# An attention and LoRA block on one core: PV in three visits, the batch loop written out, and the start of the second half reordered

## The chip, the cores and the metric

One core of one Trainium2 chip runs the kernel. The metric is device microseconds of one execution.

## The reference, cut to what matters

```python
mod = (silu(c) @ wmod)                      # six vectors of 512 for each of 4 batches
h = layernorm(x) * (1 + ca) + sa            # x: 4 batches x 512 rows x 512
q, k, v = h @ Wq.T + bq, h @ Wk.T + bk, h @ Wv.T + bv      # 32 heads of 16
att = softmax(causal(q @ k.T / 4))
x = x + ga * ((att @ v) @ Wo.T + bo)
h = layernorm(x) * (1 + cb) + sb
y = h @ W_base.T + b_base                   # base product
z = h @ A.T ; alpha = softmax(log(prior + 1e-12) + h @ R.T + rb)   # 4 active experts, rank 8
x = x + gb * (y + sum_e alpha_e * 2 * (z_e @ B_e.T))
```

## The kernel before, in words

Five engines run their own lists of instructions and meet at semaphores. TensorE (PE) multiplies, VectorE (DVE) and ScalarE (ACT) read its banks, GpSimd (POOL) masks and subtracts, SyncE (SP) issues the DMAs. For accuracy a value that PE multiplies is kept as a rounded part and a remainder ("hi" and "lo"), and each product is three: hi by hi, hi by lo, lo by hi.

**First half, attention.** `phase_a` (L853) walks slots. A unit is one of four head groups of one batch (b, o) and has 12 slots k. In a slot PE computes the maxima part of the *next* unit (`pe_max_part`, L328) and the scores of this one (`pe_score_part`, L344), each for two row halves h, in one bank for each h; behind each half come projection steps (`pe_steps`, L406 for q and k, L410 for v), and at the end of a slot a visit (`pe_visit`, L470). DVE takes the row maxima (L601) and then the bank is free; ACT exponentiates the scores (L551); POOL masks the diagonal blocks once in three slots (L713). Slots with k % 3 = 0, 1, 2 have maxima of 512, 384 and 128, and 256 columns.

A group g is half a unit, two for each; its product with V (PV, `pe_pv`, L385) goes over four key blocks in the order `PV_ORDER` = 0, 3, 1, 2, with 512, 128, 384 and 256 columns for each of four heads (two groups of 16 output partitions beside each other). It sits in the visits: group 2o-1 in slots 1 and 3, group 2o in slots 7 and 9, two blocks a visit; in slots 3 and 9 PE also transposes the output (L396), in 1 and 7 the negated maxima (L368). The steps of the projections are dealt out by `pair_groups` and `spread`: v in slots 4, 5, 6, the q/k pair in slots 8, 10, 11, and 0, 2 of the next unit. A finished q/k pair is evicted in slot 3: ACT writes the hi part (L515), DVE the lo part (L637) between and after its two maxima, which frees the banks for the next pair of steps. SP then deals the rows out by DMAs (L775), and the maxima's rows (L782).

Batches 1 and 2 are one `Fori` loop over b (L859): its body runs twice, with waits against registers. Batches 0 and 3 are straight code. The last batch loads what the second half needs: `sp_gather_expert` (L1249), raw weights (L823), `sp_load_lora` (L1281, in slot 3 of the last unit), the residual rows of x (L1265).

**Second half.** `STEPS` (L878) lists the steps in order: T (transpose of the attention output, L926, from slot 2 of the last unit on), W (output product, 12 matmuls, L936, then DVE's gate, residual and layer norm, L1133 to L1100), X (transpose of the normalised rows, modulated), ZT (LoRA down product, L973), ZN (router, softmax on DVE, L1155), F (base product, L936), ZS, FL (LoRA up product, L991, then DVE's output, L1192), L (LoRA set-up, L1108). Every engine walks the same list; DVE and POOL with two W steps moved (`tiles_first`, L902). A T or X tile goes PE, ACT (L1014, L1016: bank to HF2), DVE (L1047: hi), POOL (L1203: lo). POOL also adds the gated bias to the residual (`pool_residual`, L1236; for tile 0 it multiplies GBO first) and computes rstd (L1223), from which DVE normalises (L1100).

Part of POOL's step (L1214 to L1224):

```python
if step == ("W", 0, QB - 1):
    pool_residual(pool, 1, 0)
...
for t in [step[2] - 1] * (step[2] > 0) + [QB - 1] * (step[2] == QB - 1):
    pool.wait_ge(s_ep2, QB * n + t + 1)
```

Of the kernel before, what the change touches and what calls it, by code (L numbers as in the profile page):

```python
# [25 lines left out]
KT = D // 128  # L26
# [120 lines left out]
def adaln_block_kernel(nc, x, WqT, WkT, WvT, bqkv_cols, WoT, bo, WbT, b_base, loraAT, loraBT, bias_prior, active,  # L147
# [9 lines left out]
    with ctx:  # L157
# [56 lines left out]
        ART = sb("ART", [128, KT, 128], F32R, pbs)  # L214
        fold = sb("fold", [128, 40], F32, pbs)
# [13 lines left out]
        xh_pad = sb("xh_pad", [128, 96], F32, pbs)  # L229
        GT = sb("GT", [128, 2, 2, D], F32, pbs)  # L230
        GBO = sb("GBO", [128, D], F32, pbs)

# [46 lines left out]
        s_bf = [sem("s_bf0"), sem("s_bf1")]  # L279
# [91 lines left out]
        PV_ORDER = (0, 3, 1, 2)  # L371

# [97 lines left out]
        def pe_visit(pe, b, o, k, final, first):  # L470


            if k == 1 and not first:
                pe_pv(pe, b, 2 * o - 1, PV_ORDER[:2])
            if k == 7 and o >= 0:
                pe_pv(pe, b, 2 * o, PV_ORDER[:2])
# [4 lines left out]
            if k == 3 and not first:  # L481
                pe_pv(pe, b, 2 * o - 1, PV_ORDER[2:])
                pe_out_transpose(pe, b, 2 * o - 2)
            if k == 9 and o >= 0:
                pe_pv(pe, b, 2 * o, PV_ORDER[2:])
# [180 lines left out]
        def dve_slot(dve, b, o, k, last=False):  # L666
# [29 lines left out]
            if final and k in (0, 9):  # L696
                dve_gate(dve, k // 9)
            if o == 1 and k < 2 and not last:
# [100 lines left out]
        def sp_slot(sp, b, o, k, last=False):  # L799
# [20 lines left out]
            if last and o == 2 and k in (0, 1, 3, 4):  # L820
# [4 lines left out]
                    .then_inc(s_rawl[part], 16)  # L825
            if last and o == 2 and k == 3:
# [16 lines left out]
            if final and k == 3:  # L843
                sp_load_lora(sp)
# [8 lines left out]
        def phase_a(eng, slot):  # L853
# [5 lines left out]
            with eng.Fori(1, B - 1) as b:  # L859
                for n in range(SPLIT, 4 * SLOTS + SPLIT):  # L860
                    slot(eng, b, n // SLOTS, n % SLOTS)
# [40 lines left out]
        def tiles_first(steps):  # L902
# [4 lines left out]
            steps.insert(steps.index(("ZN", 0)) + 1, ("W", 1, 3))  # L907
            return steps
# [3 lines left out]


        def pe_tile(pe, kind, n, kt):
# [9 lines left out]
            pe.wait_ge(s_bf[i % 2], i // 2)  # L924
# [83 lines left out]
        def act_tile(act, kind, n, kt):  # L1008

            i = tile_of(kind, n, kt)  # L1010
            act.wait_ge(s_tb, i + 1)
            act.wait_ge(s_bl, i - 1 if i > 1 else 0)
            if kind == "T":
                op = nc.scalar.activation(HF2[:, i % 2, :], TB[i % 2][:, :], ACT.Identity, bias=bcol[:, 2, kt:kt + 1])  # L1014
            else:
                op = nc.scalar.activation(HF2[:, i % 2, :], TB[i % 2][:, :], ACT.Identity,  # L1016
                                          scale=modT[:, 3, kt, n:n + 1], bias=modT[:, 2, kt, n:n + 1])
            op.then_inc(s_bf[i % 2], 1)
# [24 lines left out]
        def dve_tile(dve, kind, n, kt):  # L1043

            i = tile_of(kind, n, kt)
            dve.wait_ge(s_bf[i % 2], i // 2 + 1)
# [501 lines left out]
```

## Time and profile before

| | us |
|---|---|
| runs (median of 3) | 639.72 |
| lowest, highest | 635.53, 640.2 |
| the profiled execution, its own time | 635.88 |
| its span, first to last instruction | 634.1 |
| mean granted clock of TensorE, share of full | 0.928 |

In the rows below a busy time is in us, "x" counts instructions, and the square bracket of a timeline row is the idle time of that engine just before and what ended it. Attention runs to about 498 us, the second half from there (some of its steps are in the last slots). PEclk is the granted share of 2.4 GHz; its two levels are 1.2 and 2.4 GHz.

### The profile page before, as it was taken

The numbers are of one execution on the slowest core, as the hardware profiler recorded it, in microseconds if no ns is written. First come the engines' busy times: TensorE is split into PE (matmuls) and PEld (weight loads), VectorE is DVE, ScalarE is ACT, GpSimd is POOL, SyncE is SP. The second block draws the span as 40 slices with busy tenths as digits, with TensorE's granted clock in tenths as the row PEclk, the third lists the DMA queues.
The fourth block names the chain that finished last, engine by engine and source line by source line (L and its number), as shares of the span: only waits on it lengthen the run. The fifth ranks groups of instructions, "written<-read, shape, count | busy, mean of one in ns | idle before, by whom it ended". The sixth has DMA issues, their size and how long they took to land. (4 is left out here: it accounts for less than half of the span.)

```text
span 634.1 us, 13456 instructions
## 1 busy us (share of the span) xinstructions
PE 545.1 (86%) x4532; PEld 375.9 (59%) x4532; DVE 458.7 (72%) x1492; ACT 295.8 (47%) x591; POOL 218.7 (34%) x374
## 2 busy tenths in 40 slices
PE   1839888899998989996888999997889977899996
PEld 0528555566665566664555666665445666688775
DVE  4647749687888857876495877878582678888864
ACT  0510445566665556665364666666477211213120
POOL 2300103422223232211124222222197845557540
PEclk9878679899999979999797999999589989899999
DMA  6667723543855707357253437558874642323111
GB/s 220 203 84 101 93 76 54 68 66 57 107 82 118 102 18 103 63 75 110 80 71 50 68 54 102 82 63 112 290 267 113 129 127 63 112 55 116 34 67 66
DMA packets 47581, 62.14 MB, mean 98 GB/s; under 512 B 8248, under 2 KB 23928, under 8 KB 47514
## 3 DMA queue, kind: packets, MB, share of 16 engines
q1 hardware_dynamic: 47130, 60.22, 48.4%
q0 software_dynamic: 384, 1.05, 1.2%
q8 instruction: 39, 0.64, 0.5%
q14 instruction: 28, 0.23, 0.2%
HBM read 26.91 MB, written 8.66 MB: 56 GB/s over the span
## 5 line engine op out<-in xcount | busy, mean ns | idle before, releaser
L601 DVE CUSTOM_DVE_ANT_0 bank<-bank,tri 128x512 f32<-128x512 f32 (+3 forms) x512 | 242.5, 513 | 101.7 <-PE bank L328 96.3
L551 ACT ACTIVATE PR<-bank 128x512 f32<-128x512 f32 (+1 forms) x384 | 195.0, 527 | 110.3 <-PE bank L344 107.7
L713 POOL TENSOR_SCALAR_AFFINE_SELECT PR<-PR 128x256 f32<-128x256 f32 x256 | 96.0, 411 | 306.4 <-ACT PR L551 306.3
L328 PE MATMUL bank<-KS,QS 48*128 48x512 f32 (+3 forms) x512 | 157.1, 364 | 37.2 <-DVE MB L601 17.0
L344 PE MATMUL bank<-QS,KS 50*128 50x512 f32 (+3 forms) x512 | 157.1, 368 | 8.9 <-DMA QS<-MT 4.5
L328 PEld LDWEIGHTS bank<-KS,QS 48*128 48x128 f32 x512 | 90.5, 198 | 83.2 <-DVE MB L601 50.0
L406 PE MATMUL bank<-HT,WQ 64*128 64x512 f32 (+1 forms) x360 | 115.5, 427 | 6.8 <-ACT HF L528 2.6
L406 PE MATMUL bank<-HT,WK 64*128 64x512 f32 (+1 forms) x360 | 113.3, 422 | 0.5 <-DVE WK L1410 0.5
L344 PEld LDWEIGHTS bank<-QS,KS 50*128 50x128 f32 x512 | 90.1, 197 | 16.9 <-ACT PR L551 6.8
L385 PE MATMUL bank<-PR,V 128*17 128x512 f32 (+3 forms) x1024 | 86.5, 458 | 0.8 <-POOL PR L713 0.8
L406 PEld LDWEIGHTS bank<-HT,WQ 64*128 64x128 f32 (+1 forms) x360 | 64.1, 201 | 16.8 <-issue 3.4
L410 PE MATMUL bank<-WV,HT 64*128 64x256 f32 x768 | 69.2, 298 | 5.4 <-DVE KE L637 2.9
L601 DVE DVE_READ_ACCUMULATOR2_ANT MB<- 128x1 f32 x512 | 72.2, 141 | 0.0
L410 PEld LDWEIGHTS bank<-WV,HT 64*128 64x128 f32 x768 | 61.9, 199 | 8.6 <-issue 5.2
L406 PEld LDWEIGHTS bank<-HT,WK 64*128 64x128 f32 (+1 forms) x360 | 63.6, 199 | 3.0 <-DVE WK L1410 0.9
L385 PEld LDWEIGHTS bank<-PR,V 128*17 128x17 f32 x1024 | 24.3, 99 | 50.1 <-issue 45.2
L936 PE MATMUL bank<-WB,H 128*128 128x512 f32 x192 | 49.0, 406 | 0.3 <-DVE T L1192 0.3
L936 PE MATMUL bank<-WO,AT 128*128 128x512 f32 x192 | 47.1, 398 | 0.0
L936 PEld LDWEIGHTS bank<-WB,H 128*128 128x128 f32 x192 | 36.4, 194 | 8.0 <-DVE T L1192 0.5
L936 PEld LDWEIGHTS bank<-WO,AT 128*128 128x128 f32 x192 | 35.9, 191 | 7.8 <-issue 0.4
L557 ACT ACTIVATE OE<-bank 128x512 f32<-128x512 f32 x32 | 19.1, 598 | 31.3 <-PE bank L396 22.2
L1016 ACT ACTIVATE HF<-bank,modT 128x512 f32<-128x512 f32 x16 | 12.1, 776 | 38.7 <-DVE modT L1106 11.9
(132 smaller groups left out, 582.7 us busy)
## 6 DMA issues: line engine op xcount, KB each, us to landing
QS<-QE SPq DMA_DIRECT2D x92, 128.0 KB, 4.5
KS<-KE SPq DMA_DIRECT2D x92, 128.0 KB, 7.1
ao_dram<-AO SPq DMA_DIRECT2D x16, 256.0 KB, 2.3
wm_late<-in_wmod SPq DMA_DIRECT2D x8, 512.0 KB, 6.0
AON<-ao_dram SPq DMA_DIRECT2D x4, 1024.0 KB, 7.7
X<-in_x SPq DMA_DIRECT2D x16, 256.0 KB, 5.9
out<-T SPq DMA_DIRECT2D x16, 256.0 KB, 2.0
XH<-in_x SPq DMA_DIRECT2D x3, 1024.0 KB, 7.3
```

Source lines behind the costliest of these rows:

```text
L328: mm = nc.tensor.matmul(banks[h][:, off:off + n], QS[rows(h, 48), f, j, qb * 128:(qb + 1) * 128], KS[rows(h, 48), f, j, 0:n], start=True, ...
L344: mm = nc.tensor.matmul(ST[h][:, off:off + n], KS[rows(h, 50), f, j, i * 128:(i + 1) * 128], QS[rows(h, 50), f, j, 128 * i:L], start=True, ...
L385: mm = nc.tensor.matmul(PO[32 * h4:32 * h4 + VW, 128 * i:L], V[:, i, head, :], PR[:, gi, h4, BLK_OFF[i]:BLK_OFF[i] + L - 128 * i], start=( ...
L406: return nc.tensor.matmul(dst[:, :], W[wi][tile, kt, arg * 128:(arg + 1) * 128], HT[hi][tile, kt, :], start=start, stop=stop)
L410: return nc.tensor.matmul(dst[:, 0:256], HT[hi][tile, kt, tt * 128:(tt + 1) * 128], WV[wi][tile, kt, vh * 256:(vh + 1) * 256], start=start ...
L551: nc.scalar.activation(PR[:, gi, 2 * h + jj, FILL_OFF[s]:FILL_OFF[s] + n], ST[h][:, 0:n], ACT.Exp, scale=HD ** -0.5).then_inc(s_ex[h], 1)
L557: nc.scalar.activation(OE[:, :], PO[:, :], ACT.Copy).then_inc(s_oe, 1)
L601: last = nc.vector.tensor_tensor_reduce(out=banks[h][:, off:off + n], in0=banks[h][:, off:off + n], in1=tri[:, L - n:L], scale=1.0, scalar ...
L713: last = nc.gpsimd.affine_select(out=part, in_=part, compare_op=ALU.is_ge, fill=0.0, base=0, pattern=[[0, 2], [1, 128]], channel_multiplie ...
L936: mm = nc.tensor.matmul(dst[:, :], act_parts[hi][:, kt, tt * 128:(tt + 1) * 128], w_parts[wi][:, kt, :], start=(kt == 0 and n == 0), stop= ...
L1016: op = nc.scalar.activation(HF2[:, i % 2, :], TB[i % 2][:, :], ACT.Identity, scale=modT[:, 3, kt, n:n + 1], bias=modT[:, 2, kt, n:n + 1])
```

## The change

PV of a group is done in three visits in place of two: block 0 in slot 1 or 7, blocks 3 and 1 in slot 2 or 8, block 2 in slot 3 or 9. The loop over batches 1 and 2 is written out as straight code, with constants in its waits. In the second half a T tile is now ACT (hi, from the bank) and DVE (lo, from the bank and hi); an X tile is ACT twice (the exact value, then hi) and DVE (exact minus hi); POOL has no part in tiles, and a bank is free after ACT's second pass (X) or DVE's lo (T). The LoRA set-up is split: the part with ART, fold and RPB is step A in slot 1 of the last unit, the part with ZS and BT stays as step L, after ZT in the lists of DVE and POOL; the LoRA loads go from slot 3 of the last unit to slot 5 of the one before. The residual of batch 1, tile 0, comes behind the rstd on POOL. ART and fold get places of their own, with z_pad where they were.

```diff
         ZTs = sb("ZTs", [128, L], F32, pbs)
         T2 = sb("T2", [128, 2, D], F32, pbs)
-        ART = sb("ART", [128, KT, 128], F32R, pbs)
-        fold = sb("fold", [128, 40], F32, pbs)
+        z_pad = sb("z_pad", [128, KT * 128 + 40], F32, pbs)
         BT = sb("BT", [98, D], F32R, pbs)
...
         PV_ORDER = (0, 3, 1, 2)
+        PV_PARTS = {1: (0,), 2: (3, 1), 3: (2,)}
...
-            if k == 1 and not first:
-                pe_pv(pe, b, 2 * o - 1, PV_ORDER[:2])
-            if k == 7 and o >= 0:
-                pe_pv(pe, b, 2 * o, PV_ORDER[:2])
+            part = PV_PARTS.get(k % 6)
+            if part and k < 6 and not first:
+                pe_pv(pe, b, 2 * o - 1, part)
+            if part and k > 6 and o >= 0:
+                pe_pv(pe, b, 2 * o, part)
             if k == 1 and o >= 0:
                 pe_max_transpose(pe, b, 2 * o + 1)
             if k == 7 and not final:
                 pe_max_transpose(pe, b, 2 * o + 2)
             if k == 3 and not first:
-                pe_pv(pe, b, 2 * o - 1, PV_ORDER[2:])
                 pe_out_transpose(pe, b, 2 * o - 2)
-            if k == 9 and o >= 0:
-                pe_pv(pe, b, 2 * o, PV_ORDER[2:])
             if k == 9 and not first:
...
+            if final and k == 1:
+                dve_step(dve, ("A", 0))
...
+            if last and o == 2 and k == 5:
+                sp_load_lora(sp)
...
-            if final and k == 3:
-                sp_load_lora(sp)
...
-            with eng.Fori(1, B - 1) as b:
+            for b in range(1, B - 1):
                 for n in range(SPLIT, 4 * SLOTS + SPLIT):
...
+            steps.remove(("L", 0))
+            steps.insert(steps.index(("ZT", 0)) + 1, ("L", 0))
             return steps
...
-            pe.wait_ge(s_bf[i % 2], i // 2)
+            if i > 1 and TILES[i - 2][0] == "T":
+                pe.wait_ge(s_bl, i - 1)
+            elif i > 1:
+                pe.wait_ge(s_bh, i - 1)
+                pe.wait_ge(s_xf, modulated(i - 1))
...
             act.wait_ge(s_tb, i + 1)
+            if kind == "T":
+                nc.scalar.activation(AT[n % 2][0][:, kt, :], TB[i % 2][:, :], ACT.Identity, bias=bcol[:, 2, kt:kt + 1])\
+                    .then_inc(s_bh, 1)
+                return
             act.wait_ge(s_bl, i - 1 if i > 1 else 0)
-            if kind == "T":
-                op = nc.scalar.activation(HF2[:, i % 2, :], TB[i % 2][:, :], ACT.Identity, bias=bcol[:, 2, kt:kt + 1])
-            else:
-                op = nc.scalar.activation(HF2[:, i % 2, :], TB[i % 2][:, :], ACT.Identity,
-                                          scale=modT[:, 3, kt, n:n + 1], bias=modT[:, 2, kt, n:n + 1])
-            op.then_inc(s_bf[i % 2], 1)
+            nc.scalar.activation(HF2[:, i % 2, :], TB[i % 2][:, :], ACT.Identity, scale=modT[:, 3, kt, n:n + 1],
+                                 bias=modT[:, 2, kt, n:n + 1]).then_inc(s_xf, 1)
+            nc.scalar.activation(H2[n % 2][0][:, kt, :], TB[i % 2][:, :], ACT.Identity, scale=modT[:, 3, kt, n:n + 1],
+                                 bias=modT[:, 2, kt, n:n + 1]).then_inc(s_bh, 1)
 
         def act_phase_b(act):
             for step in STEPS[1:]:
...
-            dve.wait_ge(s_bf[i % 2], i // 2 + 1)
-            nc.vector.tensor_copy((AT if kind == "T" else H2)[n % 2][0][:, kt, :], HF2[:, i % 2, :]).then_inc(s_bh, 1)
+            dve.wait_ge(s_bh, i + 1)
+            if kind == "T":
+                nc.vector.scalar_tensor_tensor(AT[n % 2][1][:, kt, :], TB[i % 2][:, :], bcol[:, 2, kt:kt + 1],
+                                               AT[n % 2][0][:, kt, :].bitcast(F32), ALU.add, ALU.subtract)\
+                    .then_inc(s_bl, 1)
+            else:
+                dve.wait_ge(s_xf, modulated(i + 1))
+                nc.vector.tensor_tensor(H2[n % 2][1][:, kt, :], HF2[:, i % 2, :],
+                                        H2[n % 2][0][:, kt, :].bitcast(F32), ALU.subtract).then_inc(s_bl, 1)
...
-            if kind == "L":
-                dve.wait_ge(s_pv, 2 * NU + 1)
-                nc.vector.memset(ZS[:, :, 96:98].bitcast(F32), 1.0)
+            if kind == "A":
+                dve.wait_ge(s_lw, 7 * 16)
                 nc.vector.memset(ART[:, :, :].bitcast(F32), 0.0)
                 link(nc.vector.memset(fold[:, :], 0.0))
                 for r in range(2):
                     nc.vector.tensor_copy(fold[64 * r:64 * r + 36, 0:36], ident[64 * r:64 * r + 36, 64 * r:64 * r + 36])
-                dve.wait_ge(s_lw, 7 * 16)
                 nc.vector.tensor_scalar(RPB[:, :, 1], RPB[:, :, 1], 1e-12, None, ALU.add)
+                nc.vector.tensor_copy(ART[:, :, 0:36], ARW[:, :, :]).then_inc(s_lset, 1)
+                dve.wait_ge(s_lset, 1)
+                nc.vector.tensor_tensor(ART[:, :, 64:100], ARW[:, :, :], ART[:, :, 0:36].bitcast(F32),
+                                        ALU.subtract).then_inc(s_lset, 1)
+            if kind == "L":
+                dve.wait_ge(s_pv, 2 * NU + 1)
+                nc.vector.memset(ZS[:, :, 96:98].bitcast(F32), 1.0)
                 link(nc.vector.tensor_copy(BT[:, :], BR[:, :]))
-                nc.vector.tensor_copy(ART[:, :, 0:36], ARW[:, :, :]).then_inc(s_lset, 1)
                 dve.wait_ge(s_pc, 4)
                 nc.vector.scalar_tensor_tensor(BT[:, :], BT[:, :].bitcast(F32), losel[0:98, :], BR[:, :], ALU.mult,
                                                ALU.add).then_inc(s_btd, 1)
-                dve.wait_ge(s_lset, 1)
-                nc.vector.tensor_tensor(ART[:, :, 64:100], ARW[:, :, :], ART[:, :, 0:36].bitcast(F32),
-                                        ALU.subtract).then_inc(s_lset, 1)
...
-        def pool_tile(pool, kind, n, kt):
-            dst = (AT if kind == "T" else H2)[n % 2]
-            i = tile_of(kind, n, kt)
-            pool.wait_ge(s_bh, i + 1)
-            nc.gpsimd.tensor_tensor(dst[1][:, kt, :], HF2[:, i % 2, :], dst[0][:, kt, :].bitcast(F32), ALU.subtract)\
-                .then_inc(s_bl, 1)
-
         def pool_phase_b(pool):
...
-            if kind in "TX":
-                pool_tile(pool, kind, n, step[2])
-            if step == ("W", 0, QB - 1):
-                pool_residual(pool, 1, 0)
...
+            if step == ("W", 0, QB - 1):
+                pool_residual(pool, 1, 0)
```

## Rows read from the trace of the kernel before

**Rows 1.** Page, part 1: busy us, share of the span, instructions.

```profile
PE 545.1 (86%) x4532; PEld 375.9 (59%) x4532; DVE 458.7 (72%) x1492; ACT 295.8 (47%) x591; POOL 218.7 (34%) x374
```

**Rows 2.** Windows by unit: us, busy by engine (count), PEclk, DMA share, GB/s.

```profile
127.10:174.40 47.30, 46.15 (x476) 30.77 (x476) 38.86 (x149) 30.75 (x65) 12.35 (x35) 1.00 0.54 77
232.20:280.50 48.30, 46.99 (x476) 30.97 (x476) 38.83 (x148) 30.86 (x65) 12.05 (x34) 1.00 0.54 74
348.40:396.80 48.40, 47.09 (x475) 31.03 (x477) 39.02 (x149) 30.91 (x65) 12.27 (x35) 1.00 0.54 74
95.80:127.10 31.30, 26.61 (x248) 18.07 (x246) 25.06 (x91) 18.04 (x37) 11.80 (x21) 0.95 0.45 61
197.90:232.20 34.30, 28.40 (x248) 19.19 (x247) 25.72 (x93) 18.17 (x37) 11.95 (x22) 0.90 0.43 66
314.90:348.40 33.50, 28.06 (x247) 18.93 (x246) 25.29 (x92) 18.13 (x36) 11.65 (x21) 0.90 0.44 65
174.40:197.90 23.50, 22.92 (x236) 15.28 (x235) 19.13 (x75) 15.38 (x32) 5.86 (x16) 1.00 0.73 119
280.50:314.90 34.40, 25.72 (x236) 16.65 (x235) 19.42 (x75) 15.56 (x33) 5.91 (x18) 0.85 0.46 88
396.80:420.90 24.10, 23.12 (x238) 15.38 (x236) 19.63 (x75) 15.59 (x33) 5.97 (x18) 1.00 0.59 81
```

**Rows 3.** Waits, 294 to 306 us: waited, times, longest.

```profile
PE bank L328 <- issue: 7.7, 1, 7.7
```

**Rows 4.** Timeline of PE, 501 to 546 us.

```profile
503.13 2.35 PE L385 MATMUL bank<-PR,V 128*17 128x512 f32 x32 [0.76 <-POOL PR L713]
...
508.84 5.73 PE L936 MATMUL bank<-WO,AT 128*128 128x512 f32 x24
517.30 1.09 PE L926 MATMUL bank<-ident,XH 128*128 128x128 f32 x8 [2.74 <-DVE XH L1100]
518.99 1.94 PE L926 MATMUL bank<-ident,XH 128*128 128x128 f32 x8 [0.59 <-ACT HF L1016]
520.58 6.29 PE L936 MATMUL bank<-WO,AT 128*128 128x512 f32 x24
530.36 2.12 PE L973 MATMUL bank<-H,ART 128*128 128x512 f32 x8 [3.49 <-DVE ART L1123]
...
544.02 0.66 PE L926 MATMUL bank<-ident,XH 128*128 128x128 f32 x4 [1.83 <-DVE XH L1100]
```

**Rows 5.** Timeline of PE, unit (0,3), slots 3 and 4.

```profile
156.14 0.50 PE L328 MATMUL bank<-KS,QS 48*128 48x512 f32 x1
...
156.57 1.27 PE L385 MATMUL bank<-PR,V 128*17 128x384 f32 x16
157.77 0.66 PE L396 MATMUL bank<-ident,OE 128*128 128x128 f32 x4
...
159.06 0.86 PE L410 MATMUL bank<-WV,HT 64*128 64x256 f32 x10 [0.20 <-DVE KE L637]
```

**Rows 6.** Timeline of DVE, unit (0,3), slot 3.

```profile
156.28 0.70 DVE L601 CUSTOM_DVE_ANT_0 bank<-bank,tri 128x512 f32<-128x512 f32 x1 [0.20 <-PE bank L328]
...
158.16 0.75 DVE L637 SCALAR_TENSOR_TENSOR KE<-bank,bcol,KE 128x512 fp32r<-128x512 f32 x1
```

**Rows 7.** Timeline of PE, unit (0,1), start of slot 3.

```profile
102.21 0.50 PE L328 MATMUL bank<-KS,QS 48*128 48x512 f32 x1 [1.29 <-DVE MB L601]
```

**Rows 8.** Timeline of POOL and of DVE, 508 to 531 us.

```profile
513.43 1.28 POOL L1246 TENSOR_TENSOR X<-X,GBO 128x512 f32<-128x512 f32 x1 [5.21 <-DMA X<-in_x]
...
515.26 1.99 DVE L1100 TENSOR_SCALAR XH<-X,lnm,rstd 128x512 f32<-128x512 f32 x2 [3.32 <-POOL rstd L1223]
...
525.33 2.30 DVE L1114 COPY fold<-ident 36x36 f32<-36x36 f32 x2
```

**Rows 9.** Timeline of SP's queue and of DVE, 454 to 479 us.

```profile
454.57 0.53 SPq L823 DMA_DIRECT2D raw_late<-in_WbT  x1
464.56 1.27 SPq L782 DMA_DIRECT2D QS<-MT  x2
...
478.19 0.43 DVE L1047 CAST AT<-HF 128x512 fp32r<-128x512 f32 x1 [3.02 <-ACT HF L1014]
```

**Rows 10.** Groups by shape: the X tiles' pass on ACT.

```profile
L1016 ACT ACTIVATE HF<-bank,modT 128x512 f32<-128x512 f32 x16 | 12.1, 776 | 38.7 <-DVE modT L1106 11.9 <-POOL H L1203 11.1 <-PE bank L926 10.1
```

More of the change, by code:

```diff
@@ L228, in adaln_block_kernel @@
         losel = sb("losel", [128, 1], F32, pbs)
-        xh_pad = sb("xh_pad", [128, 96], F32, pbs)
+        fold = sb("fold", [128, 40], F32, pbs)
+        xh_pad = sb("xh_pad", [128, 56], F32, pbs)
         GT = sb("GT", [128, 2, 2, D], F32, pbs)
         GBO = sb("GBO", [128, D], F32, pbs)
+        ART = sb("ART", [128, KT, 128], F32R, pbs)
         bank = [ctx.enter_context(nc.psum_tensor(f"bank{i}", [128, 512], F32)) for i in range(8)]
@@ L278, in adaln_block_kernel @@
         s_tb, s_bh, s_bl, s_z2 = sem("s_tb"), sem("s_bh"), sem("s_bl"), sem("s_z2")
-        s_bf = [sem("s_bf0"), sem("s_bf1")]
+        s_xf = sem("s_xf")
         s_w, s_t1, s_x1, s_st2, s_ag2, s_ep2, s_rs2, s_xh2 = (sem(n) for n in (
@@ L911, in tile_of, with modulated @@
             return TILES.index((kind, n, kt))
+        def modulated(i):
+            return sum(s[0] == "X" for s in TILES[:i])
         def pe_tile(pe, kind, n, kt):
```

## The prediction, made before the change was run

> **What bounds the kernel now.** The reader starts with the busy times of the page [rows 1]: TensorE (PE) is busy 86% of the span, VectorE (DVE) 72%, the other two less than half. That is a mean over two halves with different limits, so next come the windows by stage.
>
> *First half (attention).* I cut it into its units of twelve slots at ScalarE's (ACT's) exponentials, and write unit (b,o) for head group o of batch b. In an ordinary pair of units PE is busy 46.2 to 47.1 of 47.3 to 48.4 us and DVE 39 [rows 2]: PE sets the pace, DVE has about a fifth to spare, but not in every slot. The units (b,1), which also carry the layer norm and the transposes of the next batch, take 31.3 to 34.3 us with DVE at 25 to 26. Unit (2,0), in which the loop jumps back, takes 34.4 us where its neighbour (3,0) takes 24.1. The waits of that place show why: PE stands still for 7.7 us and waits for nothing that the profile shows ("issue") [rows 3].
>
> *Second half (from about 498 us).* The timeline of PE is one dense run of products except in four places [rows 4]: 0.76 us before the last PV (waiting for GpSimd's (POOL's) mask), 2.74 us before the first X transposes, 3.49 us before the LoRA product, 1.83 us before the X transposes of batch 1. After 550 us PE hardly rests, so little is to be had there.
>
> **The loop (removed).** What it costs is read by comparing the same unit with and without it [rows 2]:
> - The jump: unit (2,0) 34.4 minus (3,0) 24.1 = 10.3 us. 7.7 of it is the standstill [rows 3]; the rest is PE at the lower of its two clock levels after it (granted 0.85 in the window, 1.00 in the other, of 2.4 GHz).
> - Ordinary pairs: 48.3 and 48.4 inside the loop, 47.3 outside: 1.0 + 1.1 = 2.1 us.
> - Units (1,1) and (2,1): 34.3 and 33.5 against 31.3 in (0,1): 5.2 us. The granted clock is 0.90 there and 0.95 in (0,1), so part is the clock's luck. I take 4.0.
> - Units (2,0) and (3,0): 24.1 against 23.5 in (1,0): 0.6 each, 1.2 us.
>
> Sum 17.6 us. Bounds: the jump alone (10.3) below, all of it (18.8) above. What could take the cover away is straight-line code that is fetched too late; batch 0 is straight-line code of the same kind and shows no such standstill in its ordinary units (46.15 of 47.3 us busy).
>
> **PV in three visits.** No matmul is added, 32 groups get one more visit each. The visit at slot 3 (blocks 1 and 2, 640 columns) starts at 156.57 and what follows it at 157.77: 1.20 us [rows 5]. By columns the new visits take 0.96 (block 0, slot 1 or 7), 0.96 (blocks 3 and 1, slot 2 or 8) and 0.48 us (block 2, slot 3 or 9). Slots 1, 3, 7 and 9 carry no projection steps; slots 2 and 8 do, and they are the ones in which DVE has least to do (two maxima of 256 columns). So a visit at the end of slot 2 keeps PE from writing slot 3's scores while DVE runs dry. In slot 3 DVE then has a chain without a hole: maximum, QE, maximum, KE, from 156.28 to 158.91 [rows 6], and PE's next projection step (L410, same banks) starts at 159.06, after an idle of 0.20 us that ends with KE [rows 5]. After the change DVE's chain starts later by 0.96 (new visit) less 0.24 (slot 1's visit is shorter), 0.72 us, and with 0.1 for the extra switch 0.8 us. PE itself gets back in slot 3 what it gave in slot 2, so it waits for KE, and the whole unit is 0.8 us later. Slots 8 and 9 have no such chain (V is evicted by ACT): only the switch, 0.1 us.
> - Ordinary units with a QE/KE eviction in slot 3: (0,2), (0,3), (1,0), (1,2), (1,3), (2,0), (2,2), (2,3), (3,0), (3,1): ten by 0.8 = 8.0 us.
> - Units (b,1), b up to 2: PE already idles 1.29 us at the end of slot 2, for DVE [rows 7]; the new visit goes into that hole. 0. Unit (0,0) and the last two have no eviction there: 0.
> - The switch in the second half of 16 units: 1.6 us.
>
> Sum: 9.6 us lost. The trace has no visit at slot 2, so the bounds are wide: below, a gain, as far as PE's idle time goes (about 1 us a pair of units, say 5 us in all); above, both halves of all 16 units late by a full visit and a switch, (0.96 + 0.1) x 32 = 34 us. I take 9.6, as the row on KE is the nearest one.
>
> The switch itself: the last score matmul of 512 columns starts at 156.14 and PV 0.43 us later [rows 5], where 24 matmuls of 512 columns take 5.73, 0.24 each [rows 4]: 0.19 us to go in. Half of it would be there for the next fill anyway, so 0.1, between 0 and 0.2. The Trainium skill (TensorEngine Tiling (Array Packing), Tiling Modes, Key Properties) says that changing the tiling mode, not just the tile, drains the engine, and speaks so against more visits; by it each extra visit pays going in and coming out, and the sum would stand at the upper figure of 0.2, 3 us later in all, the trace's 0.19 agreeing with some such price.
>
> **Second half.** Four edits act at its start.
> 1. POOL's residual for batch 1 no longer stands ahead of the two rstd. Before, POOL waits 5.21 us for the DMA of X, adds, and only then computes rstd; DVE waits 3.32 us for that and ends its two XH at 517.25 [rows 8], and PE's X transposes at 517.30 hang on them. Without that wait XH ends at 513.9, before PE's own products, which end at 514.57 (508.84 + 5.73) [rows 4]. The 2.74 us go. With POOL's tile subtractions gone its last mask is early too: 0.7 of the 0.76 us. Together 3.4. The DMA of X(1,0) still lands at 513.4 and is then needed by DVE's add for W(1,0) only, beside the X transposes.
> 2. LoRA set-up. Its memsets, two 36x36 copies (2.30 us together, from 525.33) and the casts behind them stand on DVE and hold PE's LoRA product until 530.36, an idle of 3.49 us that ends with ART [rows 4, 8]. They move to slot 1 of the last unit, where DVE is idle for 3.02 us, and their loads to an SP gap from 455.1 to 464.56 that eight DMAs at 0.63 (1.27 for two), 5.1 us, fit into [rows 9]; SP's next row transfer is not delayed. Only the BT part stays, after ZT, off the path.
> 3. Tiles. POOL's subtraction goes from each; an X tile costs ACT a second pass of 0.78 [rows 10], and its bank is free only after it. So in the first X stage PE waits for two passes, 1.55 us, per bank: some 2.5 us of waiting that was 0.59. From the first X transposes to the LoRA product it was 13.06 us (517.30 to 530.36) [rows 4]; it will be four tiles of transposes (0.55 each, from 1.09 for two), the waits of 2.5, and 24 products at the upper clock level, 5.73 where they took 6.29 after the idle: 10.4 us, so 2.6 less. The 3.49 are in that. Sum so far 6.0.
> 4. Beside a POOL that has less to do DVE is sooner at XH of batch 1: of PE's 1.83 I count 0.7; 0.5 for the stretch at the lower clock level after that idle; 0.8 for the later tiles, whose lo part no longer waits for POOL.
>
> Sum 8.0 us saved. Bounds: 3.4 (edit 1 alone) and 10 (the four idles, 8.8, and 1.2 of clock). If the cover of the LoRA set-up is gone (its loads land late), the T tiles of the last unit start late by up to its 5.0 us (525.33 to 530.36).
>
> **Sum.** Profiled execution before 635.9 us (span 634.1 and 1.8 around it): 635.9 - 17.6 + 9.6 - 8.0 = 619.9. The median of the runs shown is 639.7, with one of three at 635.5, so the profiled one is a good run; half of the difference added, I predict 622.
>
> **Rivals.**
> - *PV's third visit costs nothing.* For: DVE is busy only 39 of 48 us in a pair, and maxima could catch up. Against: the chain to KE has no hole. Then 622 - 9.6 = 612; with a gain of 5, 607. Chance 0.22.
> - *The second half gives only edit 1.* ACT's double pass, 1.55 us a tile, becomes what PE waits for in every X stage. For: four tiles come in a row at batch 0. Against: from 550 on two tiles stand beside some 3 us of products. Then 622 + 4.6 = 627, and with the loop worth its lower bound up to 634. Chance 0.16.
> - *The third visit starves DVE in both halves and pays the drain each time.* Place: end of slots 2 and 8; price 1.06 us a visit, 34 us in all: 635.9 - 17.6 + 34 - 8.0 = 644 (slower). It decides from (17.6 + 8.0) / 32 = 0.8 us a visit. The rule on tiling modes stands behind its switch part only. For: slots 2 and 8 are equally light on DVE. Against: slot 9 has no eviction, and (b,1) has the hole. Chance 0.06.
> - *The unrolled code stalls on its fetch.* If such stalls return 10 us, the loop's worth is 7: 632. Against: straight-line batch 0. Chance 0.06.
>
> **How the numbers follow.** The forecast keeps 0.50, with its own range 615 to 628. The range 607 to 634 takes in the first two rivals and the fourth and leaves out the slower one and the tails. A measurement of this kernel can tell about 1%, 6.4 us. Faster by over 1%: the forecast, the first rival, most of the second and some of the fourth, 0.86; within 1%: 0.09; slower: 0.05.
>
> **What would show it.** The unit that jumped is as long as its neighbours and PE has no 7.7 us of "issue". Ordinary units outside the old loop, (0,2) and (0,3), are 0.8 to 1.0 us longer than before (47.3 for the pair becomes about 49), with a wait of PE's L410 on KE of about 0.9 in place of 0.20; in the old loop they are as long as those. PE's X transposes follow its products without a gap, and the LoRA product has no wait for ART. I am wrong if the pair stays at 47.3 or goes beyond 51, if stalls on "issue" appear elsewhere, or if the stretch from the last PV to the first LoRA product (503.13 to 530.36) shrinks by less than 3 us.

## The result, and the profile after

The changed kernel takes 616.38 us (median of 4 runs, 610.68 to 617.06), the kernel before beside it 639.96 (4 runs, 635.53 to 641.0): ratio 0.9625, 95% interval 0.9552 to 0.9697. It is faster, by 23.6 us where 18 were forecast. The profiled execution took 616.27 us with a span of 614.5, 19.6 less than the 634.1 of before.

The page's first part, to be read against [rows 1]:

```profile
PE 538.2 (88%) x4532; PEld 365.8 (60%) x4532; DVE 456.8 (74%) x1492; ACT 306.7 (50%) x607; POOL 172.5 (28%) x342
```

PE is still the engine that sets the pace. POOL lost 46 us, the tiles' subtractions, and ACT took 11 of them for its second passes. PE's instructions are as many as before; its 7 us less go with a mean granted clock of 0.947 in place of 0.928.

*First half.* Windows of the changed kernel, cut at the same exponentials as [rows 2] (two pairs of ordinary units, two units (b,1), the unit that jumped):

```profile
127.20:176.80 49.60, 46.84 (x476) 30.05 (x476) 38.74 (x149) 30.94 (x65) 12.36 (x35) 1.00 0.53 74
232.80:282.30 49.50, 46.75 (x475) 30.11 (x475) 38.66 (x149) 30.94 (x64) 12.25 (x34) 1.00 0.55 73
...
96.20:127.20 31.00, 26.80 (x248) 17.47 (x246) 25.94 (x91) 18.19 (x36) 11.73 (x21) 0.94 0.45 62
201.40:232.80 31.40, 26.80 (x247) 18.28 (x245) 26.12 (x91) 18.17 (x37) 11.43 (x20) 0.95 0.47 71
...
282.30:306.90 24.60, 23.23 (x238) 14.96 (x236) 19.29 (x75) 15.48 (x32) 5.96 (x18) 1.00 0.70 113
```

Three things are to be seen. The pair outside the old loop went from 47.3 to 49.6 us, and PE's busy time by only 0.7 of these 2.3: the third visit mostly costs waiting. The pair in the old loop is now as long as the one outside. Unit (2,0) went from 34.4 to 24.6: no standstill. The eight units of batches 1 and 2 take 211.1 us (176.8 to 387.9) where they took 222.4 (174.4 to 396.8), though six ordinary ones among them pay for the third visit.

PE in unit (0,3) of the changed kernel, to be read against [rows 5]:

```profile
156.69 0.39 PE L408 MATMUL bank<-HT,WQ 64*128 64x512 f32 x1
157.00 1.06 PE L387 MATMUL bank<-PR,V 128*17 128x128 f32 x16
157.99 0.50 PE L329 MATMUL bank<-KS,QS 48*128 48x512 f32 x1
...
161.30 0.86 PE L412 MATMUL bank<-WV,HT 64*128 64x256 f32 x10 [1.01 <-DVE KE L637]
```

and DVE there, against [rows 6]:

```profile
158.53 0.70 DVE L601 CUSTOM_DVE_ANT_0 bank<-bank,tri 128x512 f32<-128x512 f32 x1 [1.38 <-PE bank L329]
...
160.41 0.74 DVE L637 SCALAR_TENSOR_TENSOR KE<-bank,bcol,KE 128x512 fp32r<-128x512 f32 x1
```

The new visit stands ahead of slot 3's scores. DVE runs dry for 1.38 us where it was 0.20, its chain maximum, QE, maximum, KE starts that much later, and PE then waits 1.01 us for KE where it was 0.20.

*Second half.* PE's timeline of the changed kernel, against [rows 4]:

```profile
491.46 2.35 PE L387 MATMUL bank<-PR,V 128*17 128x512 f32 x32
...
497.18 5.72 PE L948 MATMUL bank<-WO,AT 128*128 128x512 f32 x24
502.74 1.03 PE L938 MATMUL bank<-ident,XH 128*128 128x128 f32 x8
504.97 0.63 PE L938 MATMUL bank<-ident,XH 128*128 128x128 f32 x4 [1.20 <-ACT H L1031]
506.31 0.63 PE L938 MATMUL bank<-ident,XH 128*128 128x128 f32 x4 [0.71 <-ACT H L1031]
506.69 5.73 PE L948 MATMUL bank<-WO,AT 128*128 128x512 f32 x24
512.26 1.98 PE L985 MATMUL bank<-H,ART 128*128 128x512 f32 x8
...
525.75 1.08 PE L938 MATMUL bank<-ident,XH 128*128 128x128 f32 x4 [1.81 <-DVE AT L1062]
```

Three of the four idles of [rows 4] are gone from their places: none before the last PV (0.76), none before the first X transposes (2.74), none before the LoRA product (3.49). Little of the first is gained: PE now waits 0.62 us for DVE's AO at 485.43, ahead of the products before that PV, and from the last scores of the attention to the last PV it is 7.03 us (484.43 to 491.46) where it was 7.21 (495.92 to 503.13). Waits for ACT's second pass are new, 1.20 and 0.71 us. From the last PV to the LoRA product it is 20.8 us (491.46 to 512.26) where it was 27.2. The fourth idle stayed, 1.81 where it was 1.83.

### The profile page after: what moved, and what is told of

It reads as the page before. It is cut to its first block and busy times, and to the rows that moved or that the text cites. A ratio compares the mean times of both kernels' runs of the same rounds, so it can differ in the third digit from the quotient of the medians.

```text
span 614.5 us, 12646 instructions
## 1 busy us (share of the span) xinstructions
PE 538.2 (88%) x4532; PEld 365.8 (60%) x4532; DVE 456.8 (74%) x1492; ACT 306.7 (50%) x607; POOL 172.5 (28%) x342
## 5 line engine op out<-in xcount | busy, mean ns | idle before, releaser
L329 PE MATMUL bank<-KS,QS 48*128 48x512 f32 (+3 forms) x512 | 152.3, 359 | 22.3 <-DVE MB L601 12.5
L345 PE MATMUL bank<-QS,KS 50*128 50x512 f32 (+3 forms) x512 | 151.9, 361 | 7.8 <-DMA QS<-MT 4.5
L329 PEld LDWEIGHTS bank<-KS,QS 48*128 48x128 f32 x512 | 87.0, 194 | 73.6 <-DVE MB L601 35.4
L408 PE MATMUL bank<-HT,WQ 64*128 64x512 f32 (+1 forms) x360 | 112.5, 418 | 6.8 <-issue 3.6
L408 PE MATMUL bank<-HT,WK 64*128 64x512 f32 (+1 forms) x360 | 111.5, 417 | 0.5 <-DVE WK L1423 0.5
L345 PEld LDWEIGHTS bank<-QS,KS 50*128 50x128 f32 x512 | 86.0, 193 | 14.6 <-DMA QS<-MT 5.3
L387 PE MATMUL bank<-PR,V 128*17 128x512 f32 (+3 forms) x1024 | 91.5, 455 | 0.0
L408 PEld LDWEIGHTS bank<-HT,WQ 64*128 64x128 f32 (+1 forms) x360 | 62.5, 196 | 15.8 <-issue 6.0
L387 PEld LDWEIGHTS bank<-PR,V 128*17 128x17 f32 x1024 | 20.3, 97 | 26.4 <-issue 21.7
L557 ACT ACTIVATE OE<-bank 128x512 f32<-128x512 f32 x32 | 19.1, 598 | 17.1 <-PE bank L398 8.7
L1259 POOL TENSOR_TENSOR X<-X,GBO 128x512 f32<-128x512 f32 x16 | 21.2, 1330 | 16.0 <-DMA X<-in_x 15.8
```

Of the source, the lines that this page charges most:

```text
L329: mm = nc.tensor.matmul(banks[h][:, off:off + n], QS[rows(h, 48), f, j, qb * 128:(qb + 1) * 128], KS[rows(h, 48), f, j, 0:n], start=True, ...
L345: mm = nc.tensor.matmul(ST[h][:, off:off + n], KS[rows(h, 50), f, j, i * 128:(i + 1) * 128], QS[rows(h, 50), f, j, 128 * i:L], start=True, ...
L387: mm = nc.tensor.matmul(PO[32 * h4:32 * h4 + VW, 128 * i:L], V[:, i, head, :], PR[:, gi, h4, BLK_OFF[i]:BLK_OFF[i] + L - 128 * i], start=( ...
L408: return nc.tensor.matmul(dst[:, :], W[wi][tile, kt, arg * 128:(arg + 1) * 128], HT[hi][tile, kt, :], start=start, stop=stop)
L557: nc.scalar.activation(OE[:, :], PO[:, :], ACT.Copy).then_inc(s_oe, 1)
L1259: nc.gpsimd.tensor_tensor(X1[:, n % 2, tt, :], X1[:, n % 2, tt, :], GBO[:, :], ALU.add).then_inc(s_xb, 1)
```

## Experiments

Where a median and an interval are given the kernel was timed against the kernel before (median 640.2 us there); the others are one profiled execution, read by stages. The lower level of the clock does not fall on the same places in every execution, so a difference of 1 to 2 us between two single spans, or in one unit, is not yet an effect of the edit: unit (0,0) took 28.1 to 29.6 us in these kernels, which differ little there. "Pair" is units (0,2) and (0,3) together. The edits are on the changed kernel unless another is named.

**1. The loop alone** (`e10_unroll_alone`), made from the kernel before:

```diff
-            with eng.Fori(1, B - 1) as b:
+            for b in range(1, B - 1):
```

> The kernel before with the loop over batches 1 and 2 written out, nothing else. Theory: 17 to 20 us less than before, about 621 us; unit (2,0) 23.5 us, ordinary units in batches 1 and 2 at 23.4 and 23.9 as outside. Rival (about half of the loop's cost in the two runs with it is a clock that falls by chance after the jump): 627 us or more.

Measured: 620.07 us (4 runs), ratio 0.9733 (0.9656 to 0.981), span 618.6. Unit (2,0) 23.4 (34.4 before), units (1,2), (1,3), (2,2), (2,3) together 94.5 (96.7), (1,1) and (2,1) 64.6 (67.8), (3,0) 23.4 (24.1): 17.1 us at the places that the prediction priced at 17.6. The span fell by 15.5 only, as the work before the first unit, which the edit does not touch, took 3.1 us longer in this execution. No standstill came back elsewhere: PE's longest wait on issue is 1.20 us, one in each unit (b,1), and (0,1) has that one before too (1.19). The theory holds. The rival of a stalling fetch falls, and with it the one of 627 us or more.

**2. The loop back** (`e2_loop_back`): the same two lines the other way, all else of the change kept.

> The changed kernel with the loop over batches 1 and 2 put back, all else as changed. Theory: 17.6 us more, about 634 us: 10 us in unit (2,0), with a standstill of some 8 us on issue, 1 us more for each pair of ordinary units, 1 to 2 us for (1,1) and (2,1). Rival (the wait on KE in the new order hides the loop's overhead per slot, since TensorE waits there anyway): only the jump, 10 to 11 us, about 627 us, and ordinary units in the loop within 0.1 us of those outside.

Measured: 636.09 us (10 runs), ratio 0.9952 (0.9914 to 0.999), span 634.4, 19.7 us over the changed kernel's median. The waits of 284 to 315 us:

```profile
PE bank L329 <- issue: 6.3, 1, 6.3
...
PE bank L408 <- issue: 2.9, 1, 2.9
```

The standstill is back, in two parts of 9.2 us together, and unit (2,0) takes 37.8 us where it is 24.6 without the loop. It is 13.2 us, more than the issue waits; the windows show why: the granted clock of that unit is 0.82 in place of 1.00, so PE came out of it at its lower level (1.2 GHz). Each ordinary unit in the loop is 0.3 to 0.5 us longer than in straight code (0.5 to 0.6 in the kernel before against `e10`), which the rival had at 0.1 or less.

**3. Two visits again** (`e1_two_visits`):

```diff
-        PV_PARTS = {1: (0,), 2: (3, 1), 3: (2,)}
+        PV_PARTS = {1: (0, 3), 3: (1, 2)}
```

> The changed kernel with PV back in two visits (blocks 0 and 3, then 1 and 2), all else as changed. Theory (the third visit starves VectorE before slot 3, 0.8 us, and costs a switch, 0.1 us each): ordinary units 23.4 to 23.9 us where the changed kernel has 24.5 to 25.0, TensorE's wait on KE in slot 4 back to 0.2 from 0.8 us, 11 to 12 us less in all: about 605 us, span about 603. Rival (the third visit costs nothing and unit times changed for another reason, such as the straight code): units stay at 24.5 to 25.0, 616 us.

Measured: 610.34 us (4 runs), ratio 0.9579 (0.9515 to 0.9643), span 608.9, pair 47.2. So by the medians the third visit costs 6.0 us net, not the 11 that the ordinary units would make; the two intervals overlap (0.9552 to 0.9697 for the changed kernel), so this rests on the windows more than on the times. PE's timeline of this kernel in unit (0,3), then in unit (1,1):

```profile
157.27 1.27 PE L387 MATMUL bank<-PR,V 128*17 128x384 f32 x16
...
159.75 0.86 PE L412 MATMUL bank<-WV,HT 64*128 64x256 f32 x10 [0.19 <-DVE KE L637]
...
205.05 0.49 PE L329 MATMUL bank<-KS,QS 48*128 48x512 f32 x1 [1.30 <-DVE MB L601]
...
205.95 2.33 PE L387 MATMUL bank<-PR,V 128*17 128x384 f32 x16
```

In (0,3) the wait on KE is back at 0.19. In (1,1) the hole of 1.30 us is back, and here the same visit of 16 matmuls takes 2.33 us in place of 1.27: the clock fell to its lower level behind the hole. Nine ordinary units are shorter by 10.4 us in all, but the three (b,1) are longer by 3.3 (32.5, 32.6, 32.0 against 31.0, 31.4, 31.4), (3,1) and (3,2) by 1.7. Of the 3.3, 1.2 are this fall of the clock, 1.2 are slots 7 and 8 (7.53 us against 7.14 in each of the three), and another 1.2 a low stretch at the end of (0,1), where slots 10 and 11 take 6.94 us against 5.70. This last one is luck and no gain of the third visit: unit (0,0) is 1.5 us shorter in this execution (28.1 against 29.6, granted clock 0.76 against 0.65), and of the kernels of experiment 4 the one with three visits in the first half has 28.1 and 32.6 us in these two units, the one with two has 29.6 and 31.0.

**4. Three visits in one half of a unit only** (`e3_first_half`, `e4_second_half`), the other half with two (here the edit of the first):

```diff
+        PV_TWO = {7: (0, 3), 9: (1, 2)}
...
-            part = PV_PARTS.get(k % 6)
+            part = PV_PARTS.get(k) if k < 6 else PV_TWO.get(k)
```

> The changed kernel with three visits only in slots 1 to 3 (group 2o-1); in slots 7 and 9 two visits. Theory (nearly all of the cost is the chain to KE behind slot 2): ordinary units 24.4, 0.1 below the changed kernel, wait on KE still 0.8. Rival (each extra visit costs the same, by the switch): 23.95, half of the 1.1 us back.

> The changed kernel with three visits only in slots 7 to 9 (group 2o); in slots 1 and 3 two visits. Theory: ordinary units 23.5 (0.1 above two visits everywhere), wait on KE 0.2. Rival (same price for each visit): 23.95.

Measured: spans 615.7 and 607.7. The windows of the pair, first-half kernel:

```profile
127.90:177.10 49.20, 46.44 (x475) 30.28 (x475) 38.37 (x148) 30.97 (x64) 11.96 (x33) 1.00 0.53 74
```

and second-half kernel:

```profile
127.30:174.90 47.60, 46.41 (x475) 30.34 (x475) 38.78 (x149) 30.80 (x64) 12.28 (x34) 1.00 0.55 76
```

Against the 47.2 of two visits everywhere, the visit at slot 2 costs (49.2 - 47.2) / 2 = 1.0 us a unit and brings the wait on KE; the one at slot 8 costs (47.6 - 47.2) / 2 = 0.2 and brings none. Together 1.2, which is the changed kernel's (49.6 - 47.2) / 2. The chain to KE is the cause of the larger part. That the 0.2 is the switch was not tested apart. In units (b,1) the third visit of the second half gains: slots 7 and 8 take 7.14 us in place of 7.53.

**5. Two visits of other sizes** (`e5_late_mass`, `e6_early_mass`): is it the extra visit, or PV work that stands ahead of slot 3's scores?

```diff
-        PV_PARTS = {1: (0,), 2: (3, 1), 3: (2,)}
+        PV_PARTS = {1: (0,), 3: (3, 1, 2)}
```

and `{1: (0, 3, 1), 3: (2,)}`.

> The changed kernel with two visits dealt otherwise: block 0 in slot 1 or 7, blocks 3, 1 and 2 in slot 3 or 9. Theory (what counts is how early slot 3's scores start for VectorE): VectorE's chain starts 0.2 us earlier than with blocks 0 and 3 in slot 1, TensorE no longer waits for KE (0.2 us gone), ordinary units 23.2 to 23.4 us against 23.4 to 23.9 with the old deal. Rival (only the number of visits counts): 23.4 to 23.9.

> The changed kernel with two visits: blocks 0, 3 and 1 in slot 1 or 7, block 2 in slot 3 or 9. It delays slot 3's scores as the three visits do, with one switch less. Theory: the wait on KE in slot 4 is 0.8 us as in the changed kernel, ordinary units 24.3 to 24.8, 0.2 below the changed kernel. Rival (the extra visit itself is the cost): 23.4 to 23.9 as with the old deal.

Measured: pairs 46.9 (one block ahead of the scores) and 48.6 (three), where two ahead make 47.2; spans 611.8 and 618.8. So one more block ahead of the chain costs 0.7 us a unit with no visit added. The changed kernel has the same three blocks ahead and one more visit in each half: 49.6, 0.5 more a unit. Both parts are real and the place is the larger. The late version gains in ordinary units and loses elsewhere, so its span is 2.9 above that of two even visits: units (b,1) take 32.4, 33.2 and 33.0, and in the last two of them the clock fell behind the hole (slots 3 and 4 take 5.92 and 5.50 us, where they take 4.53 at the full clock); (3,2) takes 25.8 and (3,3) up to its last scores 26.7, against 23.8 and 24.3 with two even visits.

**6. The second half, one edit undone at a time.** All three are read from the last PV to the first product of the base weights WB (24.4 us in the changed kernel, 31.0 before). The same code gives 24.4 in `e2`, `e6`, `e11` and `e12` too, but 26.0 in `e1`, `e3`, `e4` and `e5`, where the clock fell in the X stage; it did not in the three that follow.

The residual of batch 1 ahead of the rstd again (`e7_residual_first`):

```diff
+            if step == ("W", 0, QB - 1):
+                pool_residual(pool, 1, 0)
             if kind == "FL" and step[2] == 2 and n + 2 < B:
...
-            if step == ("W", 0, QB - 1):
-                pool_residual(pool, 1, 0)
```

> The changed kernel with the residual of batch 1, tile 0, back ahead of the rstd on GpSimd; all else as changed. Theory: TensorE's first X transposes wait for XH again, by 2 to 4 us; from the last PV to the first LoRA product 23 to 24 us where the changed kernel has 20.8. Rival (with the DMA queues emptier the rows land before they are asked for): 20.8 to 21.5.

```profile
505.37 1.09 PE L938 MATMUL bank<-ident,XH 128*128 128x128 f32 x8 [1.62 <-DVE XH L1121]
```

The wait before the X transposes is back in PE's timeline of this kernel, with 1.62 us of its 2.74; the stretch is 26.3 us (+1.9), the span 617.5. That is less than was expected. POOL adds X 9.2 us after the last PV here (501.49 less 492.31), where it was 10.3 before (513.43 less 503.13): the transfer itself lands earlier in the stretch.

The LoRA set-up back where it was (`e8_setup_back`):

```diff
-            if final and k == 1:
-                dve_step(dve, ("A", 0))
...
-            steps.remove(("L", 0))
-            steps.insert(steps.index(("ZT", 0)) + 1, ("L", 0))
+            steps.insert(steps.index(("L", 0)), ("A", 0))
```

> The changed kernel with the whole LoRA set-up back on VectorE behind the last X tile of batch 0 (its loads stay early). Theory: the first LoRA product waits for ART, 3 to 4 us, and from the last PV to it 24 to 25 us where the changed kernel has 20.8. Rival (without GpSimd's subtractions beside it the set-up takes under 2 us, not 5, and most of it fits before TensorE's products end): 21 to 22.5.

PE's timeline, then DVE's:

```profile
513.57 2.13 PE L982 MATMUL bank<-H,ART 128*128 128x512 f32 x8 [0.50 <-DVE ART L1135]
```

```profile
512.09 0.76 DVE L1131 COPY fold<-ident 36x36 f32<-36x36 f32 x2
```

The stretch is 25.2 us (+0.8), the span 616.5; to the first LoRA product it is 21.5. The set-up holds PE for 0.50 us, not 3.49: it takes 2.0 us from its first memset to ART, and its two copies 0.76 in place of 2.30 [rows 8]. POOL's subtractions are gone from beside them. What is left of POOL there is one addition of X, from 511.25 to 512.63, and the first copy ends with it. The rival had it.

POOL's part in the tiles back (`e9_tiles_back`):

```diff
-                pe.wait_ge(s_bl, i - 1)
...
+            pe.wait_ge(s_bf[i % 2], i // 2)
...
+            nc.gpsimd.tensor_tensor(dst[1][:, kt, :], HF2[:, i % 2, :], dst[0][:, kt, :].bitcast(F32), ALU.subtract)\
+                .then_inc(s_bl, 1)
```

> The changed kernel with the T and X tiles done in the old way (ScalarE to HF2, VectorE hi, GpSimd lo); residual and LoRA set-up stay as changed. Theory (GpSimd's subtractions hold VectorE's own operations up, as the run with the set-up back showed with 2.0 us for what took 5): from the last PV to the first LoRA product 2 to 4 us more than the changed kernel's 20.8. Rival (the tiles' route is hidden beside products, only the two moves counted): 20.8, or 1 us less since ScalarE's second pass is gone.

PE's timeline:

```profile
506.99 1.30 PE L934 MATMUL bank<-ident,XH 128*128 128x128 f32 x8 [0.57 <-ACT HF L1024]
...
514.96 0.73 PE L981 MATMUL bank<-H,ART 128*128 128x512 f32 x2 [0.27 <-POOL H L1212]
516.63 0.73 PE L981 MATMUL bank<-H,ART 128*128 128x512 f32 x2 [0.94 <-POOL H L1212]
```

PE's wait in the X stage shrinks from 1.91 to 0.57 us, and the LoRA product waits 1.21 for POOL's subtraction instead. The stretch is 24.9 us (+0.5), the span 617.4. To the first LoRA product alone it is 19.5, which is the rival's figure (1 us less), and 2 to 4 us more were expected, so at this place the theory missed. It is borne out just ahead of the stretch:

```profile
481.69 1.33 DVE L1063 TENSOR_SCALAR G<-MOD 128x128 f32<-128x128 f32 x1
...
483.26 1.17 DVE L1067 TENSOR_SCALAR G<-G 128x128 f32<-128x128 f32 x1
484.47 1.25 DVE L1069 SCALAR_TENSOR_TENSOR MOD<-G 128x128 f32<-128x128 f32 x1
```

```profile
486.49 1.04 PE L398 MATMUL bank<-ident,OE 128*128 128x128 f32 x4 [2.83 <-DVE AO L628]
```

DVE's four operations on G and MOD take 4.0 us beside POOL's, where they take 2.1 in the changed kernel and 1.0 in the kernel before. AO comes late, PE waits 2.83 us for it in place of 0.62, and the clock falls behind that idle (24 products of WO in 7.00 us in place of 5.72). From the last scores to the last PV this kernel takes 10.8 us, 3.8 more than the changed one.

In the stretch from the last PV each edit undone alone costs 1.9, 0.8 and 0.5 us, 3.2 together, while all of them are worth 6.6. Counted from the last scores it is 1.9, 0.9 and 4.3 of 6.8. The first count is what would be seen if the edits covered the same holes: with POOL out of the tiles the set-up is short and the rstd early, whether those are moved or not. But most of the tiles' cost in `e9` stands at a place where the kernel before had no such wait, so how the gain divides over the three edits stays open.

**7. GBO later** (`e12_gbo_late`). The fourth idle stayed at 1.81. DVE's timeline of the changed kernel, then POOL's:

```profile
522.36 2.58 DVE L1121 TENSOR_SCALAR XH<-X,lnm,rstd 128x512 f32<-128x512 f32 x3
```

```profile
523.28 1.38 POOL L1256 TENSOR_TENSOR GBO<-BO,GT 128x512 f32<-128x512 f32 x1
```

With no tiles to do POOL starts its next GBO just then, and the three XH take 2.58 us where they took 1.77 before. The edit keeps that one away from them:

```diff
             if kind == "FL" and step[2] == 2 and n + 2 < B:
+                pool.wait_ge(s_t2, QB * n + 2)
                 pool_residual(pool, n + 2, 0)
```

> The changed kernel with one more wait on GpSimd: GBO of batch n + 2 is multiplied only after VectorE's second output of batch n. Theory (GBO beside VectorE's three XH stretches them from 1.8 to 2.6 us and so keeps the old wait of 1.8 us before the X transposes of batch 1): the three XH take about 1.8 us and that wait falls to 1.0. Rival (the wait is set by the products of W and the layer norm ahead of XH): it stays at 1.8 us.

DVE's timeline, then PE's:

```profile
521.22 1.77 DVE L1121 TENSOR_SCALAR XH<-X,lnm,rstd 128x512 f32<-128x512 f32 x3
```

```profile
523.80 0.63 PE L938 MATMUL bank<-ident,XH 128*128 128x128 f32 x4 [1.00 <-DVE AT L1062]
```

XH is back at 1.77 and PE's wait falls by 0.81 to 1.00. The theory holds for the place. The span, 610.5, is 4 us lower, more than that place gives. Units (0,0) and (0,1), which the edit does not touch, are 2.6 us shorter and start 1.5 later; from the last scores on it is 2.9 us less, in which the 12 products of WB behind the wait take 3.06 us in place of 4.13, as the clock stays at its upper level there. One execution does not say how much of it the edit earns.

**8. Three visits only where PE had a hole** (`e11_hole_only`): in the first half of the units (b,1) up to batch 2 and in the last two units; elsewhere block 0 in slot 1 and the rest in slot 3, and two even visits in slots 7 and 9.

```diff
+        PV_TWO = {1: (0,), 3: (3, 1, 2), 7: (0, 3), 9: (1, 2)}
+        PV_THREE = {1: (0,), 2: (3, 1), 3: (2,)}
...
+            if b == B - 1 and o >= 2:
+                part = PV_THREE.get(k % 6)
+            else:
+                part = (PV_THREE if k < 6 and o == 1 and b < B - 1 else PV_TWO).get(k)
```

> The changed kernel with the third visit kept only where TensorE idles at the end of slot 2 anyway (first half of units (0,1), (1,1), (2,1)) and in the last two units; elsewhere two visits, in slots 1 and 3 with block 0 and blocks 3, 1, 2. Theory: ordinary units 23.2 to 23.7 and (b,1) units 31.0 to 31.4: 616.4 less ten by 1.3, about 604 us, span about 602. Rival (the (b,1) units were shorter with three visits only by the luck of the clock): 32 to 33 us each, about 608 us.

Its windows of the pair and of (0,1) and (1,1):

```profile
127.60:174.50 46.90, 46.13 (x476) 30.70 (x476) 38.94 (x149) 30.80 (x65) 12.42 (x35) 1.00 0.56 78
96.20:127.60 31.40, 26.79 (x248) 18.10 (x246) 25.12 (x91) 18.10 (x37) 11.88 (x21) 0.95 0.45 61
197.70:229.70 32.00, 26.80 (x247) 18.14 (x246) 25.31 (x92) 18.11 (x36) 11.60 (x20) 0.95 0.47 73
```

Measured: 606.19 us (6 runs), ratio 0.9497 (0.9439 to 0.9555), span 604.1: faster than the kernel before, and with a median 10.2 us below the changed kernel's (the two intervals only just touch). Ordinary units keep the gain of late mass. Units (b,1) take 31.4 to 32.1 where 31.0 to 31.4 was expected, since slots 7 and 8 take their 7.53 us again; (1,1) and (2,1), at about 32.0, stand at the edge of what the rival had (32 to 33). With the clock full the filled hole gives nothing by itself: (2,1) took 32.0 with two visits too (`e1`). It was not run together with the later GBO.

## Why the prediction was right, and where it was not

Three of these kernels make a ladder from before to after, one part at a time, by span:

| step | forecast | span | medians |
|---|---|---|---|
| loop written out (before to `e10`) | -17.6 | 634.1 to 618.6, -15.5 | 640.2 to 620.1 |
| second half (`e10` to `e1`) | -8.0 | 618.6 to 608.9, -9.7 | 620.1 to 610.3 |
| third visit (`e1` to after) | +9.6 | 608.9 to 614.5, +5.6 | 610.3 to 616.4 |
| all | -16.0 | -19.6 | -23.6 |

The first unit starts at 66.4 us in the kernel before, at 69.5 in `e10`, 67.2 in `e1` and 66.6 after. No edit touches what comes ahead of it, so the first step looks too small by 3.1 and the second too large by 2.3: at its own places the loop gave 17.1. Chance moves other places as well: in `e10` units (3,1) and (3,2), behind the loop, were 2.9 us shorter than before and the stretch from the last PV to WB 2.4 longer.

- **The loop.** Right in size: 17.1 measured for 17.6. The jump was worth a little more than its 10.3 (11.0 from the one side, 13.2 from the other), units (1,1) and (2,1) a little less than 4.0 (3.2). The reason also stands: the cost is a standstill in which PE waits for nothing and a stretch at the lower clock level behind it. The Trainium skill (Runtime: NRT & Kernel Launch, Instruction fetch mechanics) says that a taken branch to a target outside the pages at hand breaks the sequential prefetch and has to wait for a fetch. The traces agree: PE waits on issue for 7.7 us at the jump back before and for 9.2 in `e2_loop_back`, and nowhere for more than 1.20 in `e10` and the changed kernel, which have no loop.
- **The third visit, ordinary units.** The mechanism was right: the wait on KE went from 0.20 to 1.01 (about 0.9 was forecast), and the pair to 49.6 (about 49). The size was too low. The term was 0.8 for slot 2 and 0.1 for slot 8; experiment 4 gives 1.0 and 0.2. The visit took 0.99 us (157.00 to 157.99), and the first maximum followed the scores by 0.54 us where with two visits it followed by 0.43. The rule that the prediction weighed, the Trainium skill's drain at a change of tiling mode (TensorEngine Tiling (Array Packing), Tiling Modes, Key Properties), was priced there at 0.2 a switch from the trace; the 0.2 of slot 8 agrees with that better than with the 0.1 taken.
- **The third visit, the rest: the step that failed.** The prediction gave units (b,1) and the last ones 0, and made the whole term 9.6; it measured 5.6 (6.0 by the medians). By the spans of `e1` and the changed kernel the nine ordinary units cost 10.4; (1,1) and (2,1) gave back 1.7, and (3,1) to (3,3), up to the last scores, 0.9. The other 2.1 are luck, as the two kernels are alike there: 0.5 lie ahead of the first unit and 1.6 in the X stage, where the clock fell in `e1` and not in the changed kernel. Without them the term would have been 7.7. The 0 was right for the first half of (b,1) as long as the clock is full: slots 3 and 4 together take 4.54 with the visit in the hole and 4.53 without it. But the second halves gave 0.4 each, and in (1,1) of `e1` the clock fell behind the hole (1.2 us in slots 3 and 4). Behind a hole of 1.3 us it fell in 4 of the 12 cases of `e1`, `e4`, `e5` and `e10`, and in none of the 3 of the kernel before; where the visit fills the hole, with 0.5 us left of it at most, in none of 24, in the changed kernel, `e2`, `e3`, `e7`, `e8`, `e9`, `e11` and `e12`, nor in the 3 of `e6`, which leaves 0.9 to 1.0 us of it. I had counted the clock in the loop's term and not in this one. That the filled hole prevents the fall fits these cases, but no kernel changed the hole and nothing else, so it stays an inference.
- **The second half.** From the last scores (495.92 and 484.43 us) to the end of the span it is 8.1 us less (8.0 forecast). By place: up to the last PV 0.2 (0.7 forecast), from there to the X transposes 2.9 (2.7), from those to the LoRA product 3.5 (2.6), behind it 1.5 (2.0). So the sum came out nearly right over places that were each somewhat off. Whether each edit earned what the prediction put beside it is open, as the three undone one at a time do not add up to it at these places. PE's waits for ACT's double pass were 1.91 for the forecast 2.5. XH of batch 1 gained nothing in place of 0.7; that term failed, as POOL's GBO moved beside it. Nor did the 0.5 for the clock behind that idle come: the clock falls there in both kernels.
- **The two us for the median.** They had no cause: this time the profiled execution (616.3) and the median (616.4) agree. They and the third visit's 4.0 make up the 5.6 us between 622.0 and 616.4, the other terms nearly cancelling.
- **The rivals.** ACT's double pass did not become the bound (627), nor did the fetch (632). A free third visit would have made 612; the measured 616.4 lies between it and the forecast, a little nearer to it, so the time alone does not decide. The pair at 49.6 and the wait on KE do: the visit is not free. The slower one, 1.06 us a visit in both halves, was near the price at slot 2, for another reason (the chain to KE), and wrong about slot 8 and (b,1): with 5.6 / 32 = 0.18 us a visit on the mean it stayed far from the 0.8 at which it decides.

## What to carry to other kernels

Before work is moved ahead of a point, ask which other engine's chain starts there: the same visit costs 1.0 us ahead of a chain without a hole, 0.2 where none hangs on it, and in a hole it costs nothing (4.54 against 4.53). So place it by unit, not by one table for all, as experiment 8 did. When an edit is undone to price it, read every place that it can reach: the tiles' cost lay 3.8 us ahead of the stretch that was read. And taking work from one engine lets its next step start beside something new: look for what it meets there.

## What the hardware showed that was not expected

- DVE is slowed beside POOL even in tiny operations. Two 36x36 copies took 2.30 us beside POOL's subtractions in the kernel before, 0.76 in `e8`, where POOL worked beside the first, and 0.37 in the changed kernel, where it was idle. Three XH took 2.58 beside GBO and 1.77 without it. The slow ones end when POOL's operation does: in the kernel before, the copies at 527.63 behind POOL's second subtraction (527.59), and the tensor_scalar behind them, 1.19 us long in place of 0.17, at 528.83 behind its addition (528.80). The memset of ART took 0.48 us beside POOL's addition in `e8` and beside an idle POOL in the changed kernel. The Trainium skill (SBUF — State Buffer, SBUF: two separate sides) says that DVE and GpSimd share one pair of ports under a lock that is held for the whole instruction, and that only some forms of DVE's operations need it; these numbers agree.
- A visit of PV between score matmuls costs 0.2 us beyond its columns when nothing else hangs on it (the pair of units takes 47.6 us with one more visit in each, 47.2 without).
- The loop costs more than its jump: 0.3 to 0.6 us in each unit of some 24 us.

The subtractions on POOL in the kernel before, and the two copies on DVE in the changed kernel with POOL idle:

```profile
525.07 2.52 POOL L1203 TENSOR_TENSOR H<-HF,H 128x512 fp32r<-128x512 f32 x2
```

```profile
464.02 0.37 DVE L1134 COPY fold<-ident 36x36 f32<-36x36 f32 x2
```
